# Local attention layers: the 32-row probabilities turned by transposes, with their waits ahead of the preceding group

### What does this kernel compute?

```python
def local_attention(q, k, v):            # b, h, n, d; w = 32
    bq = q.reshape(b, h, nw, w, d)
    look = lambda t: concatenate([previous window of t, window of t], axis=3)
    bk2, bv2 = look(bk), look(bv)
    sim = jnp.einsum('bhwie,bhwje->bhwij', bq, bk2) * QK_SCALE
    sim = jnp.where(mask, -jnp.finfo(sim.dtype).max, sim)
    attn = jax.nn.softmax(sim, -1)
    out = jnp.einsum('bhwij,bhwje->bhwie', attn, bv2)

def attn_layer(x, Wqkv, qs, ksc, Wo):
    q, k, v = heads of x @ Wqkv          # 128 -> 3 * 1024
    q, k = l2norm(q) * qs, l2norm(k) * ksc   # then rotary tables
    return local_attention(q, k, v) joined @ Wo
# per layer: x = x + attn_layer(shift(x)); x = x + ffn_layer(shift(x))
```

### What does the change do?

`turn_back` uses `nc.tensor.transpose` in place of `nc.tensor.matmul` against the 32 by 32 identity. Its two waits, for `pb` and for the bank to be free, become a function of their own, `back_ready`, which is called one group of PE work earlier: ahead of `turn_p(0)`, and ahead of `scores(1)`.

```diff
                     t = tile(u, j, lag)
                     if t is None or t[1] == 0:
                         return
+                    bank, _, full, _ = tr.at(u, j, f"b{r}")
+                    for e in range(2):
+                        last = nc.tensor.transpose(bank[:, e * W:(e + 1) * W], pb[:, r, e, :], ident[0:W, 0:W])
+                    last.then_inc(full, 1)
+
+                def back_ready(r, lag=2):
+                    t = tile(u, j, lag)
+                    if t is None or t[1] == 0:
+                        return
                     uk, jk, _ = t
-                    bank, q, full, free = tr.at(u, j, f"b{r}")
+                    _, q, _, free = tr.at(u, j, f"b{r}")
                     pe.wait_ge(pb_in.sem, pb_in.after((NT - 1) * uk + jk - 1, r))
                     wait(pe, free, q)
-                    for e in range(2):
-                        last = nc.tensor.matmul(bank[:, e * W:(e + 1) * W], pb[:, r, e, :], ident[0:W, 0:W],
-                                                start=True, stop=True)
-                    last.then_inc(full, 1)
...
                 scores(0)
                 project(5)
+                back_ready(0)
                 turn_p(0)
                 turn_back(0)
                 project(4)
                 if j == 2:
                     ffn_mean()
                 turn_p(1)
+                back_ready(1)
                 scores(1)
                 turn_back(1)
```

### What did one profiled run look like?

The page is one execution under the profiler, slowest core; times in us unless marked ns, Lnnn a source line. Parts: engine busy times, 40 slices in busy tenths (PEclk is TensorE's granted clock), DMA queues, the critical chain, the costliest instruction groups (busy, mean ns, idle before and its releaser), DMA issues. The chain is left out here.

```text
span 2956.3 us, 61250 instructions
## 1 busy us (share of the span) xinstructions
PE 2732.9 (92%) x18503; PEld 2051.5 (69%) x18503; DVE 2247.2 (76%) x4285; ACT 2192.4 (74%) x5763; POOL 1679.4 (57%) x1633
## 2 busy tenths in 40 slices
PE   6886799999999999999999999999996998999998
PEld 3664677777776777677777777677774786666666
DVE  4543989888888888888898888888873545676766
ACT  2442688888888888889888888888882445777775
POOL 2442778777777777777887777777760540010100
PEclk8987899999999999999999999999997998999999
DMA  2324000100001000100010000100001000000000
GB/s 89 128 109 148 11 7 7 49 13 14 6 6 45 22 5 5 49 18 6 6 48 13 13 6 6 45 22 5 5 4 45 1 1 1 1 1 1 0 0 14
DMA packets 60847, 72.04 MB, mean 24 GB/s; under 512 B 11438, under 2 KB 41956, under 8 KB 60644
## 3 DMA queue, kind: packets, MB, share of 16 engines
q1 hardware_dynamic: 60643, 70.07, 7.5%
HBM read 40.68 MB, written 19.92 MB: 21 GB/s over the span
## 5 line engine op out<-in xcount | busy, mean ns | idle before, releaser
L1009 ACT ACTIVATE loc_ex<-loc_sm,loc_mx 128x160 f32<-128x160 f32 (+1 forms) x1536 | 624.5, 411 | 1.4 <-DVE loc_mx L1177 0.9
L1394 POOL TENSOR_TENSOR loc_ex<-loc_ex,loc_rr 128x1024 f32<-128x1024 f32 x192 | 363.6, 1894 | 274.8 <-DVE loc_rr L1151 274.0
L1357 POOL TENSOR_TENSOR loc_qk<-loc_qk,loc_t 128x512 f32<-128x512 f32 x384 | 476.1, 1266 | 26.1 <-DVE loc_t L1120 26.1
L1368 POOL TENSOR_TENSOR loc_qk<-loc_qk,loc_rn 128x512 f32<-128x512 f32 x384 | 398.4, 1068 | 147.2 <-DVE loc_rn L1102 147.2
L744 PE MATMUL banks<-loc_wh,loc_xh 128*128 128x512 f32 x576 | 291.0, 505 | 44.3 <-DVE loc_t L1120 25.7
L955 ACT ACTIVATE loc_sq<-banks 128x512 f32<-128x512 f32 x384 | 225.5, 594 | 116.2 <-PE banks L744 84.1
L1163 DVE TENSOR_TENSOR loc_sm<-banks,cst 128x960 f32<-128x960 f32 (+3 forms) x288 | 286.2, 994 | 21.4 <-PE banks L824 21.4
L972 ACT ACTIVATE loc_pT<-banks 128x512 f32<-128x512 f32 x384 | 226.7, 590 | 97.3 <-PE banks L756 97.2
L1177 DVE TENSOR_REDUCE loc_mx<-loc_sm 128x6 f32<-128x960 f32 (+3 forms) x288 | 287.1, 997 | 9.1
L1009 ACT ACTIVATION_READ_ACCUMULATOR loc_ex<-loc_sm,loc_mx 128x1 f32 x1536 | 293.4, 191 | 0.0
L1118 DVE TENSOR_TENSOR loc_qk<-banks,loc_tab 128x512 f32<-128x512 f32 x384 | 263.3, 686 | 33.5 <-ACT loc_sq L955 30.1
(11 more groups left out here) (250 smaller groups left out, 6411.6 us busy)
## 6 DMA issues: line engine op xcount, KB each, us to landing
A_raw<-L_ffn_Wqkv SPq DMA_DIRECT2D x18, 512.0 KB, 4.1
qkv_high<-A_high SPq DMA_DIRECT2D x18, 512.0 KB, 2.6
qkv_low<-A_low SPq DMA_DIRECT2D x18, 512.0 KB, 2.9
loc_wh<-qkv_high SPq DMA_DIRECT2D x36, 256.0 KB, 3.0
loc_wl<-qkv_low SPq DMA_DIRECT2D x36, 256.0 KB, 3.5
loc_Vb<-loc_V SPq DMA_DIRECT2D x288, 32.0 KB, 1.9
loc_wo<-L_ffn_Wo SPq DMA_DIRECT2D x6, 512.0 KB, 4.3
loc_w<-L_ffn_W SPq DMA_DIRECT2D x6, 341.0 KB
```

Source lines behind the costliest of these rows:

```text
L1009: last = nc.scalar.activation(ex[:, jt % 2, i, lo:W + P], sm[:, i // 2, i % 2, lo:W + P], ACT.Exp, bias=mx[:, jt % 2, i:i + 1], accum_out= ...
L1357: g.tensor_tensor(x, x, t2[:, s, :, :], ALU.add).then_inc(join_in.sem, 1)
L1368: g.tensor_tensor(x, x, rn[:, jn % 2, at:at + 8].unsqueeze(2).broadcast_to([P, 8, DH]), ALU.mult)\
L1394: g.tensor_tensor(e, e, inv.unsqueeze(2).broadcast_to([P, 8, P]), ALU.mult).then_inc(p_in.sem, 1)
```

### What were the times without the change?

| | |
|---|---|
| Time, median of 3 runs | 2959.58 us (2957.12 to 2963.34) |
| The profiled execution: its time, its span | 2958.13 us, 2956.3 us |
| Busy share of the span: PE, DVE, ACT, POOL | 92%, 76%, 74%, 57% |
| Records of PE matmuls at line 768 (`turn_back`) | 576, median 271 ns each |
| Records of PE matmuls at line 756 (`turn_p`) | 1536, mean 279 ns each |
| Time in which DVE's `stacked` (line 1187) waited for line 768, 450 to 2200 us of the span | 42.6 us in 66 waits |

### What happened to the run time?

Change in run time: -0.7%.

| | before | changed |
|---|---|---|
| Time, median | 2965.05 us (2957.12 to 2969.08, 6 runs) | 2943.31 us (2937.02 to 2950.88, 6 runs) |
| Ratio to before | | 0.993, 95% interval 0.991 to 0.995 |
| Span of the profiled execution | 2956.3 us | 2935.2 us |
| PE busy, records | 2732.9 us, 18503 | 2688.1 us, 18215 |
| DVE busy | 2247.2 us | 2256.4 us |

(The runs of before are those shown ahead and three more, taken beside runs of the changed kernel.) The kernel became 0.7% faster, about 22 us. Lines in the changed kernel have other numbers: `turn_back` is line 765, `scores` 829, `stacked` 1194, the first norms operation 1149, GpSimd's join 1364.

What follows compares the result with a forecast made beforehand. The prediction took TensorE to set the pace in the local layers: 40 us saved on its queue less 7 us given back is 33 us, giving 2927 us, with a range of 2913 to 2948.

Steps and rivals of the forecast that it cites:

- What the change takes off TensorE: In `turn_back`: four records become two, 0.56 to about 0.28 us a call; 144 calls x 0.28 = 40 us saved.
- TensorE sets the pace of the local layers: Local layers: TensorE busy 1693 of 1750 us, VectorE next at 1518; shortening TensorE's queue should shorten the run.
- What is given back: Local layers: waits return up to some 9 us, VectorE moving forward offsets part; 7 us taken back.
- a wait ahead of `scores(1)`: TensorE waits for `stacked(0)` to free b1's bank: about 0.06 us in such a step, perhaps 0.3 in step 1.
- the distance of 0.22 us: In the profiled step, `stacked(0)` ended at 1251.62 us, 0.22 us before `scores(1)` began at 1251.84.
- The other moved wait: TensorE's wait for `pb` ahead of `turn_back`: should be met in time; no size given.
- VectorE's wait for the second `turn_back`: VectorE waited 0.70 us there; this wait shrinks, so VectorE moves forward too.
- The way to the other side: Late `stacked(0)` delays `scores(1)`, passing round: 0.9 us in 72 steps, 65 us lost against 40, 2985 us; slower 0.06.

### Why the prediction came close, and where it missed

**The forecast and the outcome.** Forecast were 2927 us (2913 to 2948) and faster. Measured were 2943.31 us, at a ratio of 0.993 (0.991 to 0.995) to the kernel before: inside the range, in its upper part. The direction was right and the size was not: 33 us were forecast and 22 measured, of which only 16 stand in the local layers. That the time still fell inside the range is in part luck: what the change gives back was forecast at 7 us and was 30, and the range was wide enough to hold even that.

**What the change takes off TensorE.** The forecast was that a call of `turn_back` (it turns the 32-row probabilities) falls from four records to two and saves 0.28 us, 40 us in all. It fell from 576 records to 288, from 0.56 to 0.24 us a call: 0.32 us, 144 x 0.32 = 46 us. This term was a little too small.

**TensorE sets the pace of the local layers.** The local layers run in steps 0 to 3, one for each tile of 128 tokens. This premise was read from a mean over them, 1693 of 1750 us busy, and it fails. It holds in one step of four, the one that also carries the FFN: step 3 fell from 25.75 to 25.20 us, 12.7 us in all. In steps 0 and 1, with as much saved on TensorE, the lengths stayed at 17.31 and 17.30, and at 16.85 and 16.85 us. TensorE looked like the limit there, busy 17.0 of 17.3 us and 16.6 of 16.8 in the kernel before, but it was not: with TensorE's work as it was and half of each of GpSimd's joins left out (a join adds the second half of the rotation to q or k), the same steps of that kernel took 16.94 and 16.63 us.

**What is given back.** Forecast were 7 us, from a wait ahead of `scores(1)` of 0.06 us in step 0 and 0.3 in step 1. This is the term that was badly mis-sized: between the first and the last of the local steps the time fell by 16 us, so 30 of the 46 were given back. Two holds, one behind the other, account for 16 of these 30, and neither is enough by itself.

- The moved wait. It stands ahead of `scores(1)` and is released by VectorE's `stacked(0)`, which reads the bank that the second `turn_back` writes next. In a steady step 0 (one that does not open a layer) TensorE stood there 0.55 us, nearly all of its 0.6; VectorE waited about as long for the second `turn_back` as before, 0.36 us against 0.39. The forecast took the distance of 0.22 us from the step that opens a layer, where TensorE had stood idle for 4 us shortly before; in a steady step 0 of the kernel before, `stacked(0)` ended at 767.91 us, 0.1 us behind the start of `scores(1)` at 767.80. With the matmuls kept and only the waits moved the kernel took 2968.48 us, ratio 1.0032 (1.0019 to 1.0046) to the kernel before measured beside it: slower, and by way of step 0, 17.31 to 17.71 us. The other moved wait, for the scaled probabilities `pb`, was met in time, as forecast: the profile puts 0.6 us of TensorE's waits down to it in all of the local layers.
- GpSimd's joins. In step 1 VectorE's wait for the second `turn_back` did shrink, as forecast, from 0.59 to 0.22 us. VectorE then came earlier to its first operation on the norms of q and k, which ended only with GpSimd's last join, so that its record grew from 0.46 to 0.82 us and VectorE was no earlier behind it. The forecast did not see this at all; there is no semaphore between the two. That the joins hold is shown by halving them; that they do it by way of this record is read from the traces, as a halved join also shortens GpSimd's own queue.

**The main cause of the measured outcome.** The transposes took 46 us from TensorE. The 13 us of them in the TensorE-bound step 3 came through, and hardly any of those in steps 0 and 1: there the moved wait and GpSimd's joins, in series, held back 16 us. All distances that follow run from the first to the last local step and compare kernels with the same joins. The change as it is brought 16 us. With the second call's wait near the end of `scores(1)` it brought 20 (the kernel took 2937.13 us, ratio 0.9934, 0.9916 to 0.9952), with the joins halved in both kernels 17, and with both 32 (2901.24 us). VectorE's own work was not the main holder: with its sums of squares halved in both kernels the distance stayed at 16 us, and the 32 us came with its work whole. The last 14 of the 46 us stay open.

**The way to the other side.** The wait ahead of `scores(1)` was named as the strongest way to a slower kernel, at 0.9 us in each of 72 steps. The wait was there, and by itself it does make the kernel slower, as the kernel with only the waits moved showed. Its size was 0.5 us in step 0, 0.2 us in step 1 and nearly nothing in step 3, 17 us in all, too little to outweigh step 3.

### What carries over to other kernels?

Read which engine sets the pace step by step, not from a mean over the pipeline: here 0.6 us saved on TensorE was worth 0.55 in the step where the other engines had room, and nothing in two steps where TensorE was busy 98% of the time and yet not what set the pace. When a wait is moved ahead of a group of work, look up how long before that group its releaser ends in a steady step, not in the first one behind a pause; what the same change saves beyond that distance, the wait eats. And where removing one hold brings nothing, look for a second one behind it before ruling the first one out: only the run without both told here.

### What did the runs show of the hardware?

A VectorE operation with two inputs in SBUF, 32 columns wide, took 0.2 us alone and 0.46, 0.82 and 1.16 us beside a running GpSimd operation that reads SBUF, and ended 0.05 us behind it each time. The hold does not stand as a wait in the profile but as a longer record, so it counts as busy time: VectorE's busy time in step 1 rose from 15.84 to 16.24 us although its work was the same. VectorE's `masked`, whose one input is in PSUM, kept 0.95 us beside the same joins. The Trainium skill, "SBUF — State Buffer", section "Who interferes with whom", has this rule: an operation of VectorE with two SBUF inputs and one of GpSimd that reads SBUF contend for a shared port, by an exclusive lock, and one with at most one SBUF input, outside the modes that use two ports, is free of it. The trace agrees in both parts. With halved joins the operation took 0.27 us in the same place.

A 32-row float32 transpose costs TensorE 0.12 us (0.24 us for two), the matmul against the identity 0.28 us (0.56 for two, each as two records); the weight load beside it fell from 186 to 136 ns. The lines of the changed kernel, from the view of that source line (shortest, median and longest record in ns):

```profile
L765 PEld LDWEIGHTS banks<-cst,loc_pb x288: 132/136/140, 352.3 to 2201.4; 32*128 32x128 f32 x144
L765 PE MATMUL banks<-cst,loc_pb x288: 220/232/247, 352.3 to 2201.4; 32*128 32x32 f32 x144
```
